# Scores of a gated cross-attention on four row tiles of the array, with TensorE's turn reordered

## What was changed

The contraction of a score is only 16 channels, so the 128 rows of the array are split into four row tiles of 32 rows, each with a pair of heads: per half and pass, four matmuls of 32 rows x 128 columns, each into a bank of its own. The keys' blocks of all four batches are now built once, by VectorE, ahead of the loop, and GpSimd builds none. The four banks are also those of the transposed probabilities, two of them, so that scores and transposes now wait for each other's readers. TensorE's steps in a turn are put in another order: the transpose of the outputs, the routing logits (a turn later than before) and the token transposes now stand ahead of the scores.

```diff
-        bkh, bkl = (sbuf(f"blockk_{h}", [P, 2, KC, 8 * KV], F32R) for h in ("hi", "lo"))
+        ROW_TILES, ROWS_OF = P // (HP * D0), HP * D0
+        bkh, bkl = (sbuf(f"blockk_{h}", [P, B, KC, HP * KV], F32R) for h in ("hi", "lo"))
...
-        ps_s0, ps_s1, ps_p0, ps_p1 = bank("ps_scores0"), bank("ps_scores1"), bank("ps_pt0"), bank("ps_pt1")
+        ps_s = bank("ps_scores", ROW_TILES)
-        ps_s, ps_p = (ps_s0, ps_s1), (ps_p0, ps_p1)
+        ps_p = (ps_s[:, 2], ps_s[:, 3])
...
-                    if 0 <= i < TILES - TPB:
-                        next_block(i)
...
-                        dve.tensor_scalar(sc[:, t % NS, g * 512:(g + 1) * 512], ps_s[g][:], CLAMP, -CLAMP, ALU.min, ALU.max).then_inc(clipd, 1)
+                        dve.tensor_scalar(sc[:, t % NS, g * 512:(g + 1) * 512].rearrange("p (w n) -> p w n", w=ROW_TILES),
+                                          ps_s[:, :, g * P:(g + 1) * P], CLAMP, -CLAMP, ALU.min, ALU.max).then_inc(clipd, 1)
...
                 def scores(t):
-                    pe.wait_ge(blocked, 4 * (b + 1))
-                    if t >= 1:
+                    if t == 0:
+                        pe.wait_ge(blocked, 4)
+                        pe.wait_ge(vdone, HP * B)
+                    else:
                         pe.wait_ge(clipd, KC * t)
+                    if t >= 3:
+                        pe.wait_ge(ptd, 2 * (t - 2))
                     for g in range(KC):
-                        for n, (l, r) in enumerate(split3(qh[:, u % 2, g, ts], ql[:, u % 2, g, ts], bkh[:, b % 2, g, :], bkl[:, b % 2, g, :])):
-                            mm = nc.tensor.matmul(ps_s[g][:], l, r, start=(n == 0), stop=(n == PASSES - 1))
+                        for n in range(PASSES):
+                            for w in range(ROW_TILES):
+                                rows_of = slice(w * ROWS_OF, (w + 1) * ROWS_OF)
+                                l, r = split3(qh[rows_of, u % 2, g, ts], ql[rows_of, u % 2, g, ts], bkh[rows_of, b, g, :], bkl[rows_of, b, g, :])[n]
+                                mm = nc.tensor.matmul(ps_s[:, w, g * P:(g + 1) * P], l, r, start=(n == 0), stop=(n == PASSES - 1), tile_position=(w * ROWS_OF, 0))
                     mm.then_inc(s_ready, 1)
 
                 def transpose_probs(t):
                     pe.wait_ge(expd, t + 1)
+                    pe.wait_ge(clipd, KC * min(t + 3, TILES))
...
                 for i in range(-3, LAST):
                     if has(i - 3):
                         transpose_probs(i - 3)
-                    if has(i):
-                        scores(i)
                     if has(i - 4):
                         transpose_o(i - 4)
-                    if has(i - 3):
-                        values_of(i - 3)
-                    if has(i - 4):
-                        outputs(i - 4)
+                    if has(i - 7):
+                        route_logits(i - 7)
                     if has(i + 4) or has(i + 4 - AHEAD):
                         transpose_tokens(i + 4)
...
+                    if has(i):
+                        scores(i)
+                    if has(i - 3):
+                        values_of(i - 3)
+                    if has(i - 4):
+                        outputs(i - 4)
                     if i % 2 == 0 and has(i + 2):
                         queries((i + 2) // 2)
...
-                    if has(i - 6):
-                        route_logits(i - 6)
```

More of the change, by code:

```diff
@@ L139, in sem, with bank @@
             return used[-1]
-        def bank(name):
-            return ctx.enter_context(nc.psum_tensor(f"a0_{name}", [P, 512], F32))
+        def bank(name, *n):
+            return ctx.enter_context(nc.psum_tensor(f"a0_{name}", [P, *n, 512], F32))
         free = [shared]
@@ L162, in attention0 @@
         kgh, kgl = sbuf("k_hi", [P, KC, B * KV], F32R), sbuf("k_lo", [P, KC, B * KV], F32R)
-        bkh, bkl = (sbuf(f"blockk_{h}", [P, 2, KC, 8 * KV], F32R) for h in ("hi", "lo"))
+        ROW_TILES, ROWS_OF = P // (HP * D0), HP * D0
+        bkh, bkl = (sbuf(f"blockk_{h}", [P, B, KC, HP * KV], F32R) for h in ("hi", "lo"))
+        odd = sbuf("head_in_pair", [P, HP])
         vb = sbuf("blockv", [P, B, PAIRS, PW])
@@ L224, in heads, with keys_twice, blocks, own_head @@
             return a.rearrange("p (h k) -> p h k", k=KV)
[L226 to L233, removed]
+        def keys_twice(a, g):
+            return a[:, g, :].rearrange("p (b o k) -> p b o k", o=1, k=KV).broadcast_to([P, B, HP, KV])
+        def blocks(a, g):
+            return a[:, :, g, :].rearrange("p b (h k) -> p b h k", k=KV)
+        def own_head():
+            return odd[:].rearrange("p (a h o) -> p a h o", a=1, o=1).broadcast_to([P, B, HP, KV])
         def value_cols(h):
@@ L288, in centre @@
                     pool.tensor_tensor(xres[:, t, :], xres[:, t, :], bos[:], ALU.add).then_inc(xbias, 1)
[L290 to L297, removed]
                 def low_part(hi, lo, done, n):
@@ L401, in probs @@
                         act.wait_ge(pt_ready, 2 * t + g + 1)
-                        act.copy(pt[:, g * 512:(g + 1) * 512], ps_p[g][:]).then_inc(ptd, 1)
+                        act.copy(pt[:, g * 512:(g + 1) * 512], ps_p[g]).then_inc(ptd, 1)
                 def o_high(t):
@@ L449, in _ @@
                         wo_high()
-                    if i == 0:
+                    if i == -1:
                         values(2)
@@ L576, in _ @@
                 guarded(bqs[:], c("bq"), KC).then_inc(guard, 1)
+                dve.tensor_reduce(odd[:], c("mask").rearrange("p (w h) -> p h w", h=HP), AX.X, ALU.add).then_inc(guard, 1)
+                dve.wait_ge(guard, 4)
                 dve.wait_ge(khi, 1)
                 for g in range(KC):
-                    dve.tensor_tensor(block_heads(bkh, 0, g), batch_keys(kgh, 0, g).bitcast(F32), over_keys(c("mask")), ALU.mult).then_inc(blocked, 1)
+                    dve.tensor_tensor(blocks(bkh, g), keys_twice(kgh, g).bitcast(F32), own_head(), ALU.mult).then_inc(blocked, 1)
                 dve.tensor_tensor(kgl[:], kg[:], kgh[:].bitcast(F32), ALU.subtract).then_inc(klo, 1)
@@ L583, in _ @@
                 for g in range(KC):
-                    dve.tensor_tensor(block_heads(bkl, 0, g), batch_keys(kgl, 0, g).bitcast(F32), over_keys(c("mask")), ALU.mult).then_inc(blocked, 1)
+                    dve.tensor_tensor(blocks(bkl, g), keys_twice(kgl, g).bitcast(F32), own_head(), ALU.mult).then_inc(blocked, 1)
                 x_low(2)
@@ L683, in transpose_probs @@
                     pe.wait_ge(expd, t + 1)
+                    pe.wait_ge(clipd, KC * min(t + 3, TILES))
                     if t >= 1:
                         pe.wait_ge(ptd, 2 * t)
-                    else:
-                        pe.wait_ge(vdone, HP * B)
                     for j in range(PAIRS):
@@ L729, in _ @@
                 transpose_tokens(0)
-                keep_warm(nc, ps_p0[:], warm[:], 8)
+                keep_warm(nc, ps_p[0], warm[:], 8)
                 pe.wait_ge(nan_ready, 1)
@@ L751, in _ @@
                         values(1)
+                    if i == -1:
+                        values(2)
+                        values(3)
+                    if has(i):
[4 more added lines that the diff above has]
+                        outputs(i - 4)
                     if i % 2 == 0 and has(i + 2):
                         queries((i + 2) // 2)
-                    if i == 0:
-                        values(2)
-                        values(3)
-                    if has(i - 6):
-                        route_logits(i - 6)
         nc.clear_and_free_semaphores(used)
```

## The computation

```python
x = x + tanh(g_xattn[0]) * L0_xattn(layernorm(x), ctx)   # layer 0 attention: the part changed
x = x + tanh(g_ffn[0])   * L0_moe(layernorm(x))          # 8 experts, top 2
x = x + tanh(g_xattn[1]) * L1_xattn(layernorm(x), ctx)
x = x + tanh(g_ffn[1])   * L1_ffn(layernorm(x))

# L0_xattn
q = (query @ Wq + bq).reshape(B, Nq, 16, 16)
k = (ctx @ Wk + bk).reshape(B, 64, 16, 16)
v = (ctx @ Wv + bv).reshape(B, 64, 16, 16)
attn = softmax(clip(einsum("bhqd,bhkd->bhqk", q, k) * 16 ** -0.5, -1e4, 1e4))
out = einsum("bhqk,bhkd->bqhd", attn, v).reshape(B, Nq, 256) @ Wo + bo
```

## The kernel as it stood

| what | value |
|---|---|
| median of 3 runs | 526.07 us |
| profiled execution, its span | 523.05 us, 521.1 us |
| busy shares PE, VectorE, ScalarE, GpSimd | 85%, 64%, 53%, 57% |
| span of the layer-0 loop's score matmuls | 33.3 to 124.4 us |
| six score matmuls of one tile | 104.71 to 106.35 us: 1.64 us |
| spacing of successive weight load and matmul pairs in the output projection (L718) | 0.12 us |
| clip of one tile's scores, two instructions | 1.29 us |
| maxima of one tile (L525) | 1.21 us |
| centring of one tile on GpSimd (L287) | 1.91 us |
| one block of keys on GpSimd (L297), 12 in all | 1.05 us |

### Profiler output for the unedited kernel

How to read it: one execution, slowest core, us unless ns; L and a number is a source line. 1 busy time by engine, 2 the same in 40 slices (tenths; PEclk the granted TensorE clock), 3 DMA queues, 4 the chain that set the end, 5 groups by cost and what they waited for, 6 DMA issues and landing times. The chain is left out here.

```text
span 521.1 us, 8433 instructions
## 1 busy us (share of the span) xinstructions
PE 441.8 (85%) x2606; PEld 369.1 (71%) x2607; DVE 334.4 (64%) x802; ACT 276.0 (53%) x593; POOL 296.4 (57%) x300
## 2 busy tenths in 40 slices
PE   6288999999969969999999787459999999836885
PEld 4176999998856548888888566249878889834543
DVE  4756888888448514444444357568999998843764
ACT  2246787778736344555555464144544455404872
POOL 3216988869840123566666277268898787743210
PEclk9588999999959899999999998679999999988997
DMA  9990000000011032333333243000000000000112
GB/s 261 341 251 1 6 26 22 21 22 22 31 43 59 20 91 88 105 103 106 106 101 101 81 152 101 25 17 20 13 20 21 12 1 1 2 20 0 42 40 81
DMA packets 27587, 33.55 MB, mean 64 GB/s; under 512 B 3040, under 2 KB 22944, under 8 KB 27552
## 3 DMA queue, kind: packets, MB, share of 16 engines
q1 hardware_dynamic: 21984, 21.57, 13.1%
q0 software_dynamic: 3456, 9.44, 6.6%
q10 hardware_dynamic: 2112, 2.10, 1.3%
HBM read 23.66 MB, written 9.44 MB: 64 GB/s over the span
## 5 line engine op out<-in xcount | busy, mean ns | idle before, releaser
L1045 POOL DMA_INDIRECT ffn_gathered_tile<-normed_tokens,ffn_token_of_slot x38 | 36.5, 961 | 48.1 <-PE moe_ps_xt L1060 47.8
L1150 DVE TENSOR_TENSOR moe_at_lo<-moe_ps_at,moe_at_hi 128x256 fp32r<-128x256 f32 x40 | 17.0, 425 | 47.3 <-ACT moe_at_hi L1122 47.3
L287 POOL TENSOR_TENSOR a_scores<-a_scores,a_score_max 128x1024 f32<-128x1024 f32 x16 | 30.5, 1906 | 27.5 <-DVE a_score_max L525 27.4
L1404 PE MATMUL att_ps_y<-a_b_hi,att_pt_hi 128*128 128x256 f32 x128 | 36.9, 288 | 3.5 <-DVE att_pt_lo L1498 3.4
L1441 POOL TENSOR_TENSOR att_scores<-att_scores,att_recip 128x1024 f32<-128x1024 f32 x16 | 30.4, 1900 | 16.3 <-DVE att_recip L1492 16.3
L1094 PE MATMUL moe_ps_h<-ffn_w_hi,moe_xt_hi 128*128 x80 | 38.9, 486 | 0.8 <-DVE moe_xt_lo L1146 0.8
L1132 ACT COPY moe_expert_tile<-moe_ps_y 128x256 f32<-128x256 f32 x40 | 14.9, 373 | 41.8 <-PE moe_ps_y L1106 41.8
L1404 PE MATMUL att_ps_y<-a_b_lo,att_pt_hi 128*128 128x256 f32 x128 | 36.1, 282 | 0.0
L1404 PE MATMUL att_ps_y<-a_b_hi,att_pt_lo 128*128 128x256 f32 x128 | 36.0, 282 | 0.0
L1445 POOL TENSOR_TENSOR att_scores<-att_scores,att_score_max 128x1024 f32<-128x1024 f32 x16 | 32.2, 2014 | 5.9 <-DVE att_score_max L1502 5.9
L1094 PE MATMUL moe_ps_h<-ffn_w_hi,moe_xt_lo 128*128 x80 | 32.1, 401 | 0.0
(11 more groups left out here) (273 smaller groups left out, 1497.8 us busy)
## 6 DMA issues: line engine op xcount, KB each, us to landing
expert_out<-moe_expert_tile SPq DMA_DIRECT2D x40, 128.0 KB, 1.7
ffn_w_lo<-in_w SPq DMA_DIRECT2D x8, 512.0 KB
xres<-in_x ACTq DMA_DIRECT2D x4, 512.0 KB, 8.5
ffn_w_lo<-in_w SPq DMA_DIRECT2D x8, 256.0 KB
normed_tokens<-a_xn SPq DMA_DIRECT2D x16, 128.0 KB, 1.7
out<-xres SPq DMA_DIRECT2D x8, 256.0 KB, 2.2
foldk_wide<-in_wqt SPq DMA_DIRECT2D x2, 512.0 KB, 4.0
foldv_wide<-in_wo SPq DMA_DIRECT2D x2, 512.0 KB, 4.3
```

Of the source, the lines that this page charges most:

```text
L287: pool.tensor_tensor(heads(sc[:, p, :]), heads(sc[:, p, :]), wide(mx[:, t % 2, :], KV), ALU.subtract).then_inc(cent, 1)
L1045: pool.indirect_dma_start(xg[:, j % 2, :], None, xn_dram, bass.IndirectOffsetOnAxis(ap=token[:, j:j + 1], axis=0)).then_inc(x_in[j % 2], 16)
L1404: mm = nc.tensor.matmul(ps_y[:, 0, 0:C], l, r, start=(n == 0), stop=(n == PAIRS * PASSES - 1))
```

## Measured

Change in run time: +15.3%.

The changed kernel takes 607.59 us (median of 4 runs, 604.71 to 610.24) against 528.58 us before (4 runs): ratio 1.153, 95% interval 1.141 to 1.165. That is slower, the way that was forecast, but outside the forecast range of 550 to 588 us. Some executions of one kernel fall into a slower state, and ratios are taken over the fast runs alone, so that they differ a little from the quotient of the medians.

What follows compares the result with a forecast made beforehand. The prediction took TensorE as full in the layer-0 loop before, and a closed loop through xn as setting the turn after: twelve turns +41 us, drain about +3, first turns -3; 526 + 41 = 567 us, range 550 to 588.

Steps and rivals of the forecast that it cites:

- the length of the turn in the sum: Layer-0 loop: 7.00 + 1.24 + 0.15 + 0.5 + 0.9 = 9.8 us a turn, 3.4 us more than before.
- the twelve turns of the forecast: Turns 5 to 16 of the layer-0 loop, each 3.4 us longer: +41 us.
- The loop through xn: Layer-0 loop: scores' end to rstd 7.00 us, to xn 1.24, pickup 0.15, transposes 0.5, scores 0.9: 9.8 us a turn.
- The scores in four row tiles: Layer-0 scores: 1.64 us per tile falls to an estimated 0.9, between 0.7 four at a time and 2.8 one at a time.
- The clock: TensorE in the layer-0 loop: full clock assumed; "more if the idle TensorE loses its clock", with no size given.
- The first turns: The five first turns of the layer-0 loop win about 0.7 us each, -3 us.
- The draining turns: The draining turns of the layer-0 loop lose about 3 us.
- The row tiles' gain: Layer-0 scores: if xn comes early enough, 16 tiles each win 0.7 us, ending at 515 us; over 2% faster 0.04.

## Review

### Why the prediction was right about the loop and wrong about its size

The main cause of the loss is that TensorE's new order puts the token transposes, with xn of tile i-5 among them, ahead of the scores of tile i. xn is ready only behind the centring of tile i-1, by way of an rstd on GpSimd and ScalarE's steps, so that scores, clip, maxima, centring, rstd, xn, transposes and the next scores follow one another, once a turn. The changed kernel lost 79 us (607.59 against 528.58 us). With the token transposes put back alone, and row tiles and shared banks kept, the kernel took 546.07 us against 534.79 us before on the same chip. With the order alone changed in the old kernel it took 619.27 us against 524.41 us. With the order kept and xn asked for one turn later it took 557.7 us against 524.41 us. The wait for xn at the transposes summed to 28.6 us in the changed kernel and 42.6 us with the order alone, and it was gone when xn came a turn later.

The forecast was 41 us of loss. The step that failed is the length of the turn in the sum: it was taken as 9.8 us at the full clock, 3.4 us more than before, and the clock was put at nothing. From tile 4 to tile 15, eleven of the twelve turns of the forecast, the two profiled executions differ by 59.8 us, 5.4 us a turn.

- **The loop through xn: right in the main.** It was forecast as 9.8 us a turn at the full clock. With the idle time of TensorE filled by extra matmuls, the turns of tiles 5 to 15 took 10.0 us at a clock of 0.91, each with the token transposes right behind xn (0.05 to 0.11 us). One step of the chain had the wrong size and, in some turns, the wrong engine: from the rstd's end to xn's end 1.24 us was forecast for every turn. In the changed kernel it took 0.96 us in turns without queries and 2.4 to 2.6 us in the turns of tiles 6, 8, 10 and 12, which hold queries. There xn waits not for GpSimd but for ScalarE, which first copies the transposed probabilities, made by TensorE behind the queries, and takes the exponential. These turns took 12.7 to 13.3 us, the others of tiles 5 to 14 10.1 to 11.5 us. With the idle time filled the two kinds took 10.9 to 11.1 and 9.2 to 9.5 us: that 9.8 us came so near their mean is in part luck. No run moved the rstd or the exponential alone.
- **The scores in four row tiles: right.** 0.9 us per tile was forecast as an estimate. In the timelines the six groups of four take 0.89 us at the full clock, where six full-array matmuls took 1.64 us.
- **The clock: the term put at nothing.** The forecast sum held the clock at its full level and mentioned its loss only as "and more". In the changed kernel it was 0.65 on average from tile 5 to tile 15, against 1.00 before, and a turn took 11.7 us instead of the 10.0 us with the idle time filled: 1.6 us for each of ten turns, 16 us. This is the price by that one run, in which the clock was not whole and the extra matmuls had a wait of their own. The clock enters the chain where VectorE, in program order, waits for the values' sums before it takes the maxima: those matmuls took 3.63 us at the low level and 1.87 us at the full one. In some turns the scores ran at the low level too, 1.55 us instead of 0.89 us.
- **The first turns: wrong.** They were forecast to win 3 us in all, with the loop beginning at turn 5. From the scores of tile 0 to those of tile 4, where no xn is in play yet, they lost 3.9 us (23.9 against 20.0 us); the other 6.3 us of the 10.2 us up to tile 5 are the loop's first turn. The token transposes also wait for the low part of the tile before, which VectorE computes behind the maxima of the turn before: a shorter loop. It cost 6.7 us of waiting in the changed kernel, in these four turns, and when xn came a turn later it was the first wait on the list (11.8 us); the turns then took 8.3 us.
- **The draining turns: mis-sized.** 3 us was forecast for them, and 3.4 us for the last of the twelve turns ahead of them; 10.1 us was measured from the scores of tile 15 to the first matmul behind the loop. The clock there was 0.63 (0.86 before). With the idle time filled it was 0.93, and 5.1 us of the 10.1 us were left.
- **The start and the rest of the kernel: no term.** The traces differ by 4.0 us ahead of the first scores and by 5.4 us behind the loop. The sum had nothing for either, and no run took them apart.
- **The row tiles' gain: not seen in any run.** 0.7 us a tile was forecast. With the token transposes back, the kernel was still 2.6% slower than before (interval 0.3% to 4.8%). Its trace shows 6.2 us of waits of the scores for the copies of the transposed probabilities out of the shared banks, and a low clock in the first turns and in the drain. Which of these weighs most was not tried alone.

### What to carry to other kernels

Before a step of an in-order engine is moved forward, follow each of its operands back to its producer, and see whether that producer stands behind the step that the move puts later: if so, the move closes a loop, and its length is the new turn, however idle the engines are. An operand that arrives 0.15 us before it is used, as xn did in the kernel before, is a warning that there is no slack to spend. Where such a loop leaves TensorE idle, take the matmuls inside it at the lower clock too, since they are part of the loop.

### What the runs showed of the hardware that was not expected

- The clock rose late in the turn. In the changed kernel TensorE had work without a gap from 132.4 to 140 us and the granted clock was 0.50, the 1.2 GHz level, throughout; it was 0.95 in the stretch from 140 to 144 us, in which TensorE soon ran out of work and waited 2.55 us. It stayed at 1.00 through that wait (143 to 145 us, without a matmul), and was 0.60 from 147 to 148 us and 0.50 from there, while the values were running. So in this turn the full clock was granted largely where there was least to do. Eight useless matmuls a turn, ahead of the wait, made the kernel 26 us faster.
- Four pairs of weight load and matmul on four row tiles took 0.11 us together at the full clock and 0.21 us at the low one, as much as one full-array pair with 256 columns (0.12 us), weight loads included.
- Entering the row tiles seems to cost something of its own: the trace puts 4.2 us, 16 times, of idle TensorE before the first row-tiled matmul of a tile, with nothing that it waited for (0.17 us at the full clock, 0.33 us at the low one). With the order alone changed and the scores on the full array, at the same place behind the same transposes, it puts none there. The Trainium skill, in "TensorEngine Tiling (Array Packing)", section Tiling Modes, says that a change of tiling mode drains the engine. The idle time in this trace fits that, with these numbers; a drain as such no run here shows.
